# Weighting and adding the gathered rows in pieces of four chunks instead of one, through SBUF instead of PSUM

**Trace summary.** The page is one execution under the profiler, slowest core; times in us unless marked ns, Lnnn a source line. Parts: engine busy times, 40 slices in busy tenths (PEclk is TensorE's granted clock), DMA queues, the critical chain, the costliest instruction groups (busy, mean ns, idle before and its releaser), DMA issues.

```text
span 30860.9 us, 457454 instructions
## 1 busy us (share of the span) xinstructions
PE 15960.9 (52%) x46672; PEld 7338.0 (24%) x46672; DVE 13776.2 (45%) x26058; ACT 1571.0 (5%) x1368; POOL 23238.0 (75%) x24632
## 2 busy tenths in 40 slices
PE   3555555555555555555555555555555555555555
PEld 1222222222222222222222222222222222222222
DVE  3444444444444444444444444444444444444444
ACT  0000000000000000000000000000000000000000
POOL 7777777777777777777777777777777777777776
PEclk7666666666666666666666666666666666666666
DMA  3222222222222222222222222222222222222221
GB/s 64 29 29 29 29 29 29 29 29 29 29 29 29 29 29 29 29 29 29 29 29 29 29 29 29 29 29 29 29 29 29 29 29 29 29 29 29 29 29 25
DMA packets 1107077, 911.92 MB, mean 30 GB/s; under 512 B 682467, under 2 KB 709236, under 8 KB 1103572
## 3 DMA queue, kind: packets, MB, share of 16 engines
q0 software_dynamic: 788096, 808.59, 14.8%
q10 hardware_dynamic: 141618, 44.21, 3.2%
q1 hardware_dynamic: 174258, 33.60, 3.2%
HBM read 883.56 MB, written 26.29 MB: 29 GB/s over the span
## 4 chain that ended last, share of the span: by engine, by line
POOL 75%; issue 25%; PE 0%; POOLq 0%; DVE 0%; ACT 0%; DMA 0%; DVEq 0%
POOL rows L326 75%; POOL interest L315 0%; PE stat_ps L472 0%; PE z_ps L465 0%; POOLq L320 0%; PE turned L338 0%; POOLq L324 0%; PE score_ps L449 0%; PE score_ps L444 0%; PE z_ps L383 0%; PE z_ps L478 0%; PE z_ps L385 0%; POOLq L322 0%; PE score_ps L371 0%; DVE gate L733 0%
## 5 line engine op out<-in xcount | busy, mean ns | idle before, releaser
L326 POOL DMA_INDIRECT rows<-masked_emb,ids_ok x24500 | 23116.5, 944 | 7479.6 <-issue 7479.6
L673 DVE COPY featT<-turned 128x512 f32<-128x512 f32 x3200 | 2208.3, 690 | 9859.3 <-PE turned L338 9637.6
L383 PE MATMUL z_ps<-featT,w_row 128*64 128x512 f32 x6400 | 4398.2, 796 | 4252.2 <-DVE featT L673 4252.2
L338 PE MATMUL turned<-ident,rows 128*128 128x128 f32 x12800 | 2692.9, 351 | 5603.4 <-DMA rows<-masked_emb,ids_ok 5069.8
L385 PE MATMUL z_ps<-prodT,wparts 128*64 128x512 f32 x6400 | 4012.2, 729 | 0.0
L338 PEld LDWEIGHTS turned<-ident,rows 128*128 128x128 f32 x12800 | 1831.7, 179 | 8590.6 <-DMA rows<-masked_emb,ids_ok 6335.8
L428 PE MATMUL z_ps<-hidden,w_plain 128*64 128x512 f32 x3200 | 2054.3, 974 | 1839.0 <-DVE hidden L745 1839.0
L774 DVE TENSOR_TENSOR z_ps<-rows,score_ps 128x512 f32<-128x512 f32 x3200 | 2206.6, 695 | 103.3
L674 DVE TENSOR_TENSOR prodT<-turned,queryT 128x512 f32<-128x512 f32 x3200 | 2174.6, 680 | 0.0
L762 DVE TENSOR_TENSOR interest<-interest,z_ps 128x512 f32<-128x512 f32 x3200 | 2157.0, 679 | 0.0
L430 PE MATMUL z_ps<-gate,w_gated 128*64 128x512 f32 x3200 | 1779.0, 866 | 480.2 <-DVE gate L733 480.2
(11 more groups left out here) (66 smaller groups left out, 5819.3 us busy)
## 6 DMA issues: line engine op xcount, KB each, us to landing
rows<-masked_emb SPq DMA_DIRECT2D x70400, 0.2 KB
rows<-masked_emb ACTq DMA_DIRECT2D x70400, 0.2 KB
rows<-masked_emb,ids_ok POOLq DMA_INDIRECT x24500, 3.4
masked_emb<-emb ACTq DMA_DIRECT2D x1, 25000.0 KB
ids_raw<-ids SPq DMA_DIRECT2D x202, 64.0 KB
sp_ids<-byte_ids SPq DMA_DIRECT2D x201, 1.5 KB
act_ids<-byte_ids ACTq DMA_DIRECT2D x200, 1.5 KB
interest<-emb,query_ids POOLq DMA_INDIRECT x128
```

The lines of the kernel that those rows point to most:

```text
L326: pool.indirect_dma_start(rows[:, par, t, :], None, masked_emb, bass.IndirectOffsetOnAxis(ids_ok[:, par, t:t + 1], 0)).then_inc(gathered[p ...
L338: last = pe.transpose(turned[:, c % 2, r * P:(r + 1) * P], src[:, 2 * r:2 * r + 2, :].rearrange("p t d -> p (t d)"), ident[:, :])
L383: pe.matmul(z, w_row[:, :], featT[:, c % RING, :], start=True, stop=False)
L673: dve.tensor_copy(featT[:, c % RING, :], turned[:, c % 2, :]).then_inc(chunk_copied, 1)
```

**Timings so far.**

- time, median of 3: 30917.79 us (30917.55 to 30917.89)
- the profiled execution: its own time: 30862.83 us
- its span: 30860.9 us
- GpSimd (POOL) busy: 23238.0 us, 75%
- TensorE (PE) busy: 15960.9 us, 52%
- VectorE (DVE) busy: 13776.2 us, 45%
- ScalarE (ACT) busy: 1571.0 us, 5%

**Reference program.**

```python
def dice(x, alpha):
    norm = (x - x.mean(axis=0)) / jnp.sqrt(x.var(axis=0, ddof=1) + EPS)
    p = jax.nn.sigmoid(norm)
    return alpha * x * (1.0 - p) + x * p
query = emb[x[:, -1]]
ub = emb[behaviors] * mask                     # mask: id > 0
feat = jnp.concatenate([q, ub, q - ub, q * ub], axis=-1)
h = dice(feat @ au_W1 + au_b1, au_a1)          # 256 -> 32
h = dice(h @ au_W2 + au_b2, au_a2)             # 32 -> 16
score = h @ au_W3 + au_b3
interest = (ub * score * mask).sum(axis=1)
m = jax.nn.relu(jnp.concatenate([interest, query], axis=-1) @ mlp_W1 + mlp_b1)
m = jax.nn.relu(m @ mlp_W2 + mlp_b2)
out = jax.nn.sigmoid((m @ mlp_W3 + mlp_b3)[:, 0])
```

**Change tried.** At the 199 positions before the last, the 16 multiplications and 16 additions of one chunk become 4 and 4 of four chunks each (2048 elements in a partition). The products go to a half of `gate1`, an SBUF tile that is idle at that point, in place of a PSUM bank; the addition therefore reads both of its operands from SBUF. The last position keeps the old form. The counts that others wait for are adapted.

```diff
+    QUADS = CHUNKS // 4
...
-                    pe.wait_ge(interest_done, (S - 1) * CHUNKS + c + 1)
+                    pe.wait_ge(interest_done, (S - 1) * QUADS + c + 1)
...
-                    pe.wait_ge(weighted, S * CHUNKS)
+                    pe.wait_ge(weighted, (S - 1) * QUADS + CHUNKS)
...
+                def quad(j):
+                    return (slice(4 * j * CHUNK_TILES, 4 * (j + 1) * CHUNK_TILES),
+                            gate1[:, (j % 2) * 4 * COLS:(j % 2 + 1) * 4 * COLS].rearrange("p (t d) -> p t d", d=D))
+
+                def weight_quad(j):
+                    t, weighted_rows = quad(j)
+                    if j >= 2:
+                        dve.wait_ge(interest_done, s * QUADS + j - 1)
+                    dve.tensor_tensor(weighted_rows, rows[:, par, t, :],
+                                      score_ps[:, t].rearrange("p (t a) -> p t a", a=1
+                                                               ).to_broadcast([P, 4 * CHUNK_TILES, D]),
+                                      ALU.mult).then_inc(weighted, 1)
+
+                def add_quad(j):
+                    t, weighted_rows = quad(j)
+                    if j == 0:
+                        dve.wait_ge(interest_cleared, 1)
+                    dve.wait_ge(weighted, s * QUADS + j + 1)
+                    dve.tensor_tensor(interest[:, t, :], interest[:, t, :], weighted_rows, ALU.add
+                                      ).then_inc(interest_done, 1)
...
                 def add_chunk(c):
                     t = slice(c * CHUNK_TILES, (c + 1) * CHUNK_TILES)
-                    if c == 0:
-                        dve.wait_ge(interest_cleared, 1)
-                    dve.wait_ge(weighted, s * CHUNKS + c + 1)
+                    dve.wait_ge(weighted, (S - 1) * QUADS + c + 1)
...
+                if not last:
+                    for j in range(QUADS):
+                        weight_quad(j)
+                        if j >= 1:
+                            add_quad(j - 1)
+                    add_quad(QUADS - 1)
+                    dve.sem_inc(rows_free, 1)
+                    return
                 for c in range(CHUNKS):
                     t = slice(c * CHUNK_TILES, (c + 1) * CHUNK_TILES)
                     if c >= 2:
-                        dve.wait_ge(interest_done, s * CHUNKS + c - 1)
+                        dve.wait_ge(interest_done, (S - 1) * QUADS + c - 1)
```

**Effect.** Run time went up by 4.2%.

The changed kernel takes 32206.87 us (median of 4, 32200.38 to 32207.56) against 30917.84 us for the kernel before (median of 4, 30917.55 to 30918.77). The ratio is 1.0416, with a 95% interval of 1.0403 to 1.0429: slower by 1289 us. Its profiled execution has a span of 32205.4 us, 1344.5 us more than that of before: the profiled execution of the kernel before took 30862.83 us, 55 us less than its median here, and nothing on record shows where these 55 us lie.

What follows compares the result with a forecast made beforehand. GpSimd's indirect gathers were taken to bound the kernel: 24500 at 1.249 us stay 30596 us, the beginning and last position's tail stay as before, and VectorE's saving adds nothing, giving 30917 us, range 30880 to 30990 us.

Steps and rivals of the forecast that it cites:

- What set the end: On GpSimd: indirect gathers, 75%, and the gap between them, 25%, form the chain that ended last; none waited for a buffer.
- The saving on VectorE: Eight long VectorE instructions replacing 32 save 3 to 5 us in a position, under 1000 us in all, becoming idle time.
- 24500 gathers at 1.249 us stay 30596 us: On GpSimd: the gathers, busy and idle time together, keep their 30596 us of the 30861 us span after the change.
- the old trace: Rows before the change show no gather held up by VectorE, but hold no addition reading both operands from SBUF.
- a slower end: Whole kernel: time slower by over 0.2%, chance 0.18.
- the rival: VectorE additions reading two SBUF operands stop GpSimd: up to 2.7 us each, 2160 us, near 33080 us; slower end's chance 0.18.

**Why the prediction was wrong.**

**What set the end was read rightly.** The kernel is bound by 24500 indirect gathers that GpSimd issues one after the other, 1.249 us each; in the changed kernel they and their gaps are still 100% of the chain that ended last, and GpSimd still waits for no buffer. With the four-chunk pieces and the products in PSUM the kernel took 30862.11 us against 30862.01 us for the kernel before in the same runs. The saving on VectorE was rightly expected to be worth nothing, and its size was near the estimate of 3 to 5 us in a position: the multiplications and additions of one took 17.9 us in place of 20.9 us (VectorE is busy 515 us less over the run).

**The step that failed is "24500 gathers at 1.249 us stay 30596 us".** It took a gather's busy time as fixed; in the changed kernel it rose from 23116.5 to 24457.4 us, and the period of a gather from 1.249 to 1.304 us. In the trace before no gather was longer than 993 ns, but that trace held no long VectorE instruction with both tensor operands in SBUF, and the change brings in 796 of them. The prediction saw this and called the old trace weak evidence, yet gave a slower end a chance of only 0.18 and left it out of the sum and of the range.

**The main cause of the slower time: a GpSimd gather that starts while an addition reads both its operands from SBUF is held until that addition ends.** The gathers' busy time grew by 1340.9 us and the span by 1344.5 us; 796 gathers, one for each such addition, took over 1 us, and none did in the kernel before. With the additions reading their second operand from PSUM, and the products still written to SBUF in instructions as long as before, the time was 30862.16 us, that of the kernel before, and a gather took 944 ns instead of 998 on average. The Trainium skill, page "SBUF — State Buffer", section "Who interferes with whom", says that a VectorE instruction with two SBUF inputs contends with a GpSimd instruction that reads SBUF, and not with one that only writes it, since its second input comes through the shared read interface. The traces agree: indirect gathers, which read ids from SBUF, took up to 3.07 us instead of 0.94, and with direct copies in their place, which read no ids, a copy took 0.53 us under an addition as elsewhere. That the reading of the ids is what stops was not shown by itself, and the only SBUF operands tried were `interest` and `gate1`.

**The price of the rival.** The prediction's strongest way to a slower end was this very mechanism. It was put at 2.7 us for each of 796 additions, 33080 us, or 31900 us if half were hidden; that last sum is wrong, 30917 and half of 2160 make about 32000. Measured were 1.68 us for each and 32206.87 us, between the two. An addition takes 2.28 us, not four times 0.68, and when it begins the gather under way goes on; only the next one is held, so the time until that one comes is not lost. The first gather held in a position loses 1.46 us (median), the next three 2.02, 2.02 and 0.95 us, set by the 1.25 us period of the gathers.

**The size of the pieces matters only together with SBUF.** With pieces of one chunk and the products in SBUF the kernel took 31048.73 us, 187 us more than the 30862.01 us of the kernel before in the same runs; the changed kernel lies 1345 us above that. Yet the additions with two SBUF operands then take longer in all (2160 against 1802 us). A short addition catches at most one gather, mostly near its end for 0.07 us; a long one catches one for 1 to 2 us.

**What to carry to other kernels.**

When GpSimd's indirect gathers bound a kernel, count the VectorE instructions with two SBUF tensor operands as part of the gathers' chain, however idle VectorE is, and leave one operand in PSUM; here that alone decided between 30862 and about 32200 us. A chain of gathers and "issue" alone and an unchanged list of waits do not exclude a new dependence between engines: look at the shortest, median and longest of the instruction that bounds, and at what runs beside the longest. Larger pieces on an engine that nothing waits for brought nothing here, and they lengthened the time for which each piece holds up another engine.

**What the runs showed that was not expected.**

- The stop has sharp edges. In the changed kernel a stretched gather ends 0.81 us after the addition, so it waits at a point 0.13 us into its 0.94 us. One that starts in the last 0.12 us of an addition is unharmed: with one-chunk pieces through SBUF 177 gathers did, and none took more than 0.96 us. At the other edge what counts is which began first: of the gathers that were under way when an addition began, even the 21 that were less than 0.13 us old took at most 0.95 us, while every gather that started more than 0.04 us after an addition's start, and more than 0.15 us before its end, was held (794 of them, and 2325 with one-chunk pieces through SBUF). The gather of 14126.65 to 14127.59 us, for one, took 0.94 us with an addition from 14127.46 us. The additions were not delayed in return, 2284 ns against 2279 ns with an operand in PSUM.
- With pieces of one chunk and the products in SBUF, gathers and additions fell into step: gathers at 1.32 us instead of 1.25, each losing 0.07 us, once one was caught and until the additions of the position ended.
- With direct copies of fixed rows in place of the indirect gathers, GpSimd was released by VectorE's queue at 14152.83 us while two additions still ran to 14156.5 us: the increment that frees `rows` did not wait for the additions queued ahead of it. The last reader of `rows`, a multiplication (14149.84 us, 2.29 us long), had ended by then.
